# Cross-attention in a fused decoder layer: left-over keys turned behind the next scores, rows turned at the start of a group

### What is the reference?

```python
x = x + self_attention(layernorm(x))
q = heads(layernorm(x) @ Wq) * scale
k, v = split(ctx @ Wkv); k, v = concat(null_k, k), concat(null_v, v)   # 155 keys
o = softmax(q @ k.T) @ v
x = x + (layernorm(o @ Wout) * ln_scale + ln_bias)
x = x + experts(layernorm(x))       # top-1 of 8 experts, capacity 512
```

### Which lines change?

In a crossing tile TensorE turns the left-over keys behind the first two bursts of the next tile's scores, not at the start of the tile, and ScalarE copies them behind the first burst's exponentials. In the first tile of a group the first turn of rows comes ahead of the output products; the two banks of the row turns are exchanged; ScalarE makes the second high half behind the first burst's exponentials, and VectorE the second low half behind the first burst's scaling. `cross` on VectorE does two transposes of 512 columns in place of eight of 128, and in the first tile of a group comes ahead of the statistics of `y`. SyncE issues the rows' loads behind the DMA of the even heads' probabilities.

```diff
--- before.py
+++ after.py
@@ -1583,10 +1583,10 @@
                 for k in range(G):
                     need(sp, s["x_turned"], G * i + k + 1)
                     sp.dma_start(xn[:, k, :], x1_tiles[:, G * (i + 2) + k, :]).then_inc(s[f"x_loaded{k}"], 16)
+            if crossing(n + 1):
+                cross(n + 1)
             if t == 3 and there(i + 1):
                 load_rows(i + 1)
-            if crossing(n + 1):
-                cross(n + 1)
 
         def cross(n):
 
@@ -1702,7 +1702,7 @@
         def xt_copy(i, k):
             need(act, s["x_turned"], G * (i - 1) + k + 1)
             act.activation(xt_h[:, :, k * P:(k + 1) * P],
-                           (q_bank if k % 2 else xy_bank).rearrange("p (k t) -> p k t", k=KD),
+                           (xy_bank if k % 2 else q_bank).rearrange("p (k t) -> p k t", k=KD),
                            ACT.Copy).then_inc(s["x_high"], 1)
 
         def ot_copy(n, u):
@@ -1825,7 +1825,7 @@
                     act.activation(xt_h[:, k, :], first_banks[k], ACT.Copy).then_inc(s["first_high"], 1)
             if n >= NT:
                 return
-            if tiled(n):
+            if tiled(n) and not crossing(n):
                 pt_copy(n, 0)
             if n == NT - 1:
                 expert_split(6)
@@ -1833,9 +1833,12 @@
                 route_exp(i - 1)
             if turning:
                 xt_copy(i + 1, 0)
-                xt_copy(i + 1, 1)
             if tiled(n + 1):
                 expo(n + 1, 0)
+            if crossing(n):
+                pt_copy(n, 0)
+            if turning:
+                xt_copy(i + 1, 1)
             if tiled(n):
                 pt_copy(n, 2)
             if turning:
@@ -1912,23 +1915,19 @@
             dve.tensor_tensor(p, p, heads.rearrange("p h (j k) -> p j k h", k=1)
                               .to_broadcast([P, end - first, L2, 2]), ALU.mult).then_inc(s["s_scaled"], 1)
 
-        def cross(n, u):
-
-            if u == 1:
-                need(dve, s["p_moved"], 64 * n)
-            for g in ((0, 1) if u == 1 else (2, 3)):
-                for h in range(2):
-                    o = 2 * P * g + h
-                    block = moved[:, o:o + 2 * P - 1:2]
-                    last = dve.transpose(block, block)
+        def cross(n):
+
+            need(dve, s["p_moved"], 64 * n)
+            for h in range(2):
+                block = moved[:, h:4 * 2 * P:2]
+                last = dve.transpose(block, block)
             last.then_inc(s["p_blocked"], 1)
 
         def pt_copy(n, u):
 
             if crossing(n):
                 if u == 4:
-                    cross(n, 1)
-                    cross(n, 4)
+                    cross(n)
                 return
             need(dve, s["pt_turned"], rounds(n) + u + 1)
             dve.tensor_copy(pt[:, 4 * u:4 * u + 4, :], pt_bank.rearrange("p (c t) -> p c t", c=4))\
@@ -2300,8 +2299,6 @@
                 pt_copy(n, 1)
             if tiled(n + 1):
                 top(n + 1, 1)
-            if turning:
-                xt_copy(i + 1, 1)
             if t == 1 and there(i + 2):
                 x_stats(i, 0)
             if t == 2 and there(i - 1):
@@ -2325,12 +2323,13 @@
                 x_norm(0, 1)
             if turning:
                 xt_copy(i + 1, 3)
+                cross(n)
                 need(dve, s["x2_made"], n - 1)
                 norm_stats("y", n - 1, row(n - 2), EPS1)
             if n == NT - 1:
                 need(dve, s["numbered"], 1)
                 dve.tensor_copy(numbers[:, :], numbers_i[:, :]).then_inc(s["numbered"], 1)
-            if tiled(n):
+            if tiled(n) and not turning:
                 pt_copy(n, 4)
             if n == 1:
 
@@ -2445,7 +2444,7 @@
                               start=g == 0, stop=False, skip_group_check=True)
             need(pe, s["pt_evac_act"], 3 * n + 3)
             if crossing(n):
-                need(pe, s["p_blocked"], 2 * n)
+                need(pe, s["p_blocked"], n)
             else:
                 need(pe, s["pt_evac"], 2 * (n - crossed(n)) + 2)
             for g in range(4):
@@ -2494,11 +2493,11 @@
             need(pe, s["x_normed"], G * (i - 2) + k + 1)
             need(pe, s["x_low"], G * (i - 1) + k - 1)
             if k % 2:
+                need(pe, s["l_evac"], G * (i - 1) - 2)
+            else:
                 need(pe, s["q_evac"], KI * (i - 1))
-            else:
-                need(pe, s["l_evac"], G * (i - 1) - 2)
             for c in range(KD):
-                last = pe.transpose((q_bank if k % 2 else xy_bank)[:, c * P:(c + 1) * P],
+                last = pe.transpose((xy_bank if k % 2 else q_bank)[:, c * P:(c + 1) * P],
                                     xn[:, k, c * P:(c + 1) * P], ident[:, :])
             last.then_inc(s["x_turned"], 1)
 
@@ -2614,15 +2613,17 @@
                 return
             past, now, ahead, asked = tiled(n - 1), tiled(n), tiled(n + 1), there(i + 1)
             turning, shown = asked and t == 0, tiled(n - 2)
-            if now:
+            if now and not crossing(n):
                 turn_p(n, 0)
+            if turning:
+                turn_x(i + 1, 0)
             if past:
                 output(n - 1, 0, 2)
-            if turning:
-                turn_x(i + 1, 0)
             if ahead:
                 scores(n + 1, 0)
                 scores(n + 1, 1)
+            if crossing(n):
+                turn_p(n, 0)
             if now:
                 turn_p(n, 1)
             if turning:
```

### What did one profiled run look like?

How to read it: one execution, slowest core, us unless ns; L and a number is a source line. 1 busy time by engine, 2 the same in 40 slices (tenths; PEclk the granted TensorE clock), 3 DMA queues, 4 the chain that set the end, 5 groups by cost and what they waited for, 6 DMA issues and landing times.

```text
span 1278.8 us, 31553 instructions
## 1 busy us (share of the span) xinstructions
PE 1249.4 (98%) x12132; PEld 1004.3 (79%) x12132; DVE 947.5 (74%) x2065; ACT 663.2 (52%) x1868; POOL 411.9 (32%) x477
## 2 busy tenths in 40 slices
PE   9999999999999999999999999999999999999998
PEld 8988677777777777887878877878788876788886
DVE  6649688887876777877878778787776886665563
ACT  4456333433333655656556465565655743755552
POOL 3213444444441112212131221312213232565353
PEclk9999999999999999999999999999999999999999
DMA  8542144444324222324233253341424114754620
GB/s 271 168 137 67 60 159 165 146 159 146 122 69 133 83 75 89 102 66 158 84 108 116 59 166 84 103 121 59 133 79 145 51 42 132 243 191 151 201 89 23
DMA packets 141540, 152.09 MB, mean 119 GB/s; under 512 B 69769, under 2 KB 92833, under 8 KB 141394
## 3 DMA queue, kind: packets, MB, share of 16 engines
q1 hardware_dynamic: 133074, 126.49, 31.7%
q0 software_dynamic: 8320, 23.62, 5.3%
HBM read 97.35 MB, written 56.23 MB: 120 GB/s over the span
## 4 chain that ended last, share of the span: by engine, by line
PE 81%; DVE 10%; ACT 5%; issue 2%; DMA 1%; POOL 0%; SPq 0%; DVEq 0%; POOLq 0%; ACTq 0%
PE bank L71 20%; PE bank L73 18%; PE bank L72 18%; PE bank L2429 6%; PE bank L2461 4%; PE bank L2413 3%; PE bank L2444 2%; ACT b_prob L1681 2%; PE bank L1306 2%; PE bank L1276 2%; DMA raw<-in_L_xattn_Wkv_dram 1%; PE bank L1250 1%; PE bank L2994 1%; DVE b_prob L1912 1%; PE bank L2512 1%
## 5 line engine op out<-in xcount | busy, mean ns | idle before, releaser
L1681 ACT ACTIVATE b_prob<-bank,b_neg_top 128x155 f32<-128x155 f32 x496 | 187.1, 408 | 119.6 <-DVE b_neg_top L1901 119.6
L71 PE MATMUL bank<-turned_h,big_h 128*128 128x512 f32 x320 | 131.2, 410 | 3.2 <-ACT wide L1688 2.0
L1901 DVE TENSOR_REDUCE b_neg_top<-bank 128x6 f32<-128x930 f32 (+1 forms) x93 | 92.1, 1014 | 55.0 <-PE bank L2429 55.0
L73 PE MATMUL bank<-turned_h,big_l 128*128 128x512 f32 x320 | 125.3, 392 | 0.0
L72 PE MATMUL bank<-turned_l,big_h 128*128 128x512 f32 x320 | 125.0, 391 | 0.0
L71 PE MATMUL bank<-b_wo_h,b_ot_h 128*128 128x512 f32 x256 | 112.4, 439 | 2.2 <-ACT b_ws L1718 2.0
L1681 ACT ACTIVATION_READ_ACCUMULATOR b_prob<-bank,b_neg_top 128x1 f32 x496 | 104.2, 210 | 0.0
L73 PE MATMUL bank<-b_wo_h,b_ot_l 128*128 128x512 f32 x256 | 101.6, 397 | 0.0
L72 PE MATMUL bank<-b_wo_l,b_ot_h 128*128 128x512 f32 x256 | 100.9, 394 | 0.0
L1912 DVE TENSOR_TENSOR b_prob<-b_prob,b_recip 128x930 f32<-128x930 f32 (+1 forms) x93 | 95.0, 1021 | 3.2
L1616 POOL TENSOR_TENSOR b_y_rstd<-b_var,minus_half 128x1 f32<-128x1 f32 x32 | 21.8, 682 | 206.9 <-DVE b_var L1891 206.7
(11 more groups left out here) (362 smaller groups left out, 3366.3 us busy)
## 6 DMA issues: line engine op xcount, KB each, us to landing
wide<-in_L_ffn_W_dram SPq DMA_DIRECT2D x16, 1024.0 KB, 5.4
even_probs<-b_prob SPq DMA_DIRECT2D x27, 512.0 KB, 3.3
b_pt<-even_probs SPq DMA_DIRECT2D x108, 128.0 KB, 3.3
slot_rows<-empty_row SPq DMA_DIRECT2D x8, 1032.0 KB, 5.5
a_xr<-in_x_dram SPq DMA_DIRECT2D x32, 256.0 KB, 2.9
x_scratch<-a_xr SPq DMA_DIRECT2D x32, 256.0 KB, 2.5
tiles<-x_scratch SPq DMA_DIRECT2D x32, 256.0 KB, 3.9
rows<-x_scratch SPq DMA_DIRECT2D x32, 256.0 KB, 3.8
```

What stands on the lines that cost most here:

```text
L71: pe.matmul(out, lh, rh, start=first, stop=False)
L73: return pe.matmul(out, ll, rh, start=False, stop=last)
L1681: last = act.activation(prob[:, n % 2, j, h:h + 2 * L2 - 1:2], burst_banks(n, b)[:, h, o:o + L2], ACT.Exp, bias=neg_top[:, n % 2, h, j:j + 1],
L1901: dve.tensor_reduce(neg_top[:, n % 2, :, first:end], burst_banks(n, b)[:, :, 0:(end - first) * L2].rearrange("p h (j k) -> p h j k", k=L2) ...
```

### What were the times without the change?

| what | value |
|---|---|
| time, median of 3 runs | 1281.88 us (1280.31 to 1283.15) |
| the profiled execution: time, span | 1280.47 us, 1278.8 us |
| TensorE matmul (PE) busy | 1249.4 us, 98% of the span |
| VectorE (DVE) busy | 947.5 us, 74% |
| ScalarE (ACT) busy | 663.2 us, 52% |
| GpSimd (POOL) busy | 411.9 us, 32% |
| granted TensorE clock | 0.998 of full speed |

### What happened to the run time?

The kernel now needs 3.2% more time.

The changed kernel takes 1322.88 us (median of 4 runs, 1321.47 to 1330.24) against 1282.52 us: 40.4 us more, a ratio of 1.0325 with a 95% interval of 1.029 to 1.0361. The forecast was 1316 us, 1302 to 1325.

A forecast was written before the change was run, and what follows sets the result against it. The prediction took TensorE, 98% busy over the span, to bound the kernel: 1281.88 us, plus 37.8 us of new waits, less 3.7 us of saved waits, gave 1316.0 us, with 1302 to 1325 us in 8 of 10 cases.

The forecast's parts named there:

- The scores start sooner: In a tile of the cross-attention stage, the next tile's scores start 0.41 us sooner after the change, at 571.70.
- the copy ends a fixed time after them: ScalarE's copy of left-over keys, behind the first burst of exponentials, ends 5.10 us after the scores began, at 576.80.
- TensorE gets there first and waits: TensorE reaches the next transposes at 575.40, the bank comes free at 576.80: a new wait of 1.40 us per tile.
- Nothing to catch up on later: Later in each of the 27 tiles there is nothing for TensorE to catch up on, so the 37.8 us stay lost.
- The saving: Waits of TensorE for low halves and for the output copy, 1.7 and 2.0 us in all, go: 3.7 us less.
- the delay: New wait of 1.40 us in each of 27 tiles, turning tiles taken alike: 37.8 us more.
- the other parts don't count: Merged vector transposes and moved loads shorten only work that TensorE doesn't wait for; no term in the sum.

### Why the forecast of a slower kernel held, and which terms were mis-sized

**The main cause** of the 40.4 us is one copy's place in ScalarE's order. The change put the copy of the left-over keys (27 of a head's 155, whose probabilities TensorE transposes, or turns, into a bank that ScalarE then empties) behind the first burst of exponentials, and TensorE, the engine that bounds the kernel, needs that copy's bank for its next transposes. In each of 27 tiles it stands idle for 1.31 to 1.52 us until that copy ends, 37.5 us in all, and between starts of instructions the delays are 41.9 us. The cross-attention stage up to a wait in its last tile, which both kernels have, grew by 40.5 us. The waits for this copy, with one of 0.7 us that was there before, are 38.2 us. With the copy after four exponentials instead of six, the waits were 18.1 us and the kernel took 1301.74 us. With the copy ahead of all six, they were 5.2 us and it took 1292.37 us. With the left-over part of the change alone (TensorE's turn and ScalarE's copy of these keys moved, all else as before) it took 1334.02 us, and with everything else alone 1285.96 us, against 1283.19 us before.

**The scores start sooner, and the copy ends a fixed time after them.** The forecast had the scores 0.41 us sooner in the tile, since four transposes no longer stand ahead of them, and the copy ending 5.10 us after the scores begin, because exponentials hang on maxima and these on scores. Measured in the same tile of the changed kernel: 584.35 - 582.88 = 1.47 us to the scores instead of 1.91, so 0.44 us; and 588.83 + 0.62 - 584.35 = 5.10 us to the end of the copy. Both held.

**TensorE gets there first and waits.** The forecast was a delay of 1.40 us in each of 27 tiles, 37.8 us. Measured between starts: 1.47 to 1.49 us in most, 1.60 us in the tile behind each turning tile (the first of a group, where rows are turned too), and 1.68 us in the turning tiles, which the forecast took alike. ScalarE's order is what makes this a wait: the copy's input lay ready at 586.80, and it started at 588.83, right behind the sixth exponential, 2.03 us later. The Trainium skill says the same in "PSUM — Partial Sum Buffer", section "Engine vs sequencer instructions": the queue of ScalarE is a strict first-in, first-out one. The trace agrees, with these 2.03 us.

**Nothing to catch up on later.** This held. From the second turn, whose bank the copy frees, to the product behind the third turn are 2.37 us in the same tile (589.50 to 591.87), and 2.36 us before (575.40 to 577.76).

**Two terms were mis-sized, both to the same side.** The saving is the first. The forecast took off 3.7 us: all of the waits for low halves (1.7 us) and for the copy of the output product (2.0 us). Measured, 0.7 us of them went: the first fell to 1.0 us, the second stayed at 2.0 us in 6 waits, since the first turn of rows only took the place that the turn of left-over keys had held ahead of the same wait. The second is the delay: 41.9 us between starts, where the forecast had 37.8 us from one tile, 1.40 us for all. With both as measured, its sum would have been 1281.88 + 41.9 - 0.7 = 1323.1 us, and 1322.88 us was measured. That it comes so near is in part luck: the interval of the ratio covers 37 to 46 us, and the stage grew by 40.5 us and not by 41.2 us.

**That the other parts don't count** was forecast for the merged vector transposes and the moved loads, from TensorE not waiting for them. It held to within some 2 us. VectorE's block transposes fell from eight of 271 ns to two of 686 ns in a tile, 0.8 us less work, and nothing was gained by it: with the left-over keys left where they were, the kernel took 1285.96 us against 1283.19 us, and the stage up to the wait in its last tile was 1.8 us longer than before, by 0.3 to 0.4 us in each turning tile. Which part costs that stays open.

### What carries over to other kernels?

Before an instruction is moved behind others on an engine that is half idle, look for who waits for its result, and add up what then stands ahead of it: the copy's engine was busy for only 52% of the span, and its place still cost 3%. When one bank serves several turns by turns, the turn that fills it and the copy that empties it belong together: once TensorE's turn stood behind the scores, none of the three places tried for the copy brought the time back, 1322.88, 1301.74 and 1292.37 us against some 1283 us. And putting one copy back may hand the wait to the next copy behind the same burst, as 7.8 us were here. Count the distances between starts, since a delay of 0.37 us showed as 0.21 us of idle time, and one of 1.47 us as 1.32.

### What did the runs show of the hardware?

A wait can cost more than its length. With the left-over part of the change alone TensorE stood idle for 2.00 to 2.02 us in the turning tiles, and behind four of these six waits it ran at a granted clock of 0.50, 1.2 GHz, for some 3 us: the same turns and six products took 3.87 to 4.00 us instead of 2.41. In that execution, of 1341.86 us, this added 6.2 us. The kernel's median is 1334.02 us where its waits alone had led me to expect 1320 to 1326 us; how much of that the clock makes in the other executions was not measured by itself. The waits of 1.31 to 1.52 us in the changed kernel, 27 of them, were followed by a clock of 1.00 each time.

The length of the wait did not decide it alone. All six profiled executions, of the kernel before, the changed one and the four experiments, have the same wait of 2.23 to 2.25 us in the last tile. Four of them ran at 0.50 behind it and took 5.4 us for the same transposes and products, two ran at 1.00 and took 3.8 us. So two profiles of one stage can differ by 1.5 us through this alone; here it made the stage's growth look like 38.9 us instead of 40.5, and hid the 1.8 us that the other parts of the change cost.
